# A causal convolution's halo across chunks in a Mamba-style kernel: three columns copied by VectorE, the halo made by GpSimd

## What was changed

VectorE no longer computes `edge`. Once per pair of tiles it copies the last three columns of both tiles from PSUM into a new buffer `tail`. In slot 14 of the step GpSimd multiplies `tail` by the taps for all eight tiles in one instruction (128 x 8 x 3 x 3), adds the bias in one, and sums the shifted parts in two more. ScalarE's tanh, which overwrites the PSUM bank, waits for the copy in place of the edge. The small statistics tiles become slices of one tile.

```diff
--- before.py
+++ after.py
@@ -152,7 +152,8 @@
         xn = sb("xn", P, TB, D)
         rnt, rnt_gate = sb("rnt", P, KD, T), sb("rnt_gate", P, KD, T)
         kept = sb("kept", P, KEPT, 4, TB)
-        edge = sb("edge", P, ET, TAPS - 1)
+        edge, tail = sb("edge", P, ET, TAPS - 1), sb("tail", P, ET, TAPS - 1)
+        tail_taps = sb("tail_taps", P, ET, TAPS - 1, TAPS - 1)
         hv = sb("hv", P, 2, 2, T)
         x = sb("x", P, ET, T)
         low = sb("low", P, T)
@@ -180,8 +181,9 @@
         top8 = sb("top8", P, TB, TOP)
         stat6 = sb("stat6", P, TB, 6)
         mvx, mvz, mvh, mvo = (sb(f"mv{n}", P, TB, 2) for n in "xzho")
-        small = {n: sb(f"s_{n}", P, TB) for n in
-                 ("varx", "ms", "r2", "varz", "rz", "nz", "varh", "rh", "nh", "nmx", "se", "rs", "ts", "varo", "ro", "no")}
+        of_chunk = ("varx", "ms", "r2", "varz", "rz", "nz", "varh", "rh", "nh", "nmx", "se", "rs", "ts", "varo", "ro", "no")
+        stats = sb("stats", P, len(of_chunk), TB)
+        small = {n: stats[:, k] for k, n in enumerate(of_chunk)}
 
 
         bank = stack.enter_context(nc.psum_tensor("bank", [P, 2, SPAN], F32))
@@ -222,7 +224,8 @@
         rnt_stored = loads_of("rnt_stored", "norm", 1)
         win_loaded = [loads_of(f"win_loaded{k}", "prep", 2) for k in range(2)]
         in_done, xin_ready = signal("in_done", "prep", ET), signal("xin_ready", "prep", PAIRS)
-        conv_done, edge_ready = signal("conv_done", "prep", ET), signal("edge_ready", "prep", ET)
+        conv_done = signal("conv_done", "prep", ET)
+        tail_ready, edge_ready = signal("tail_ready", "prep", PAIRS), signal("edge_ready", "prep", 1)
         th_ready, x_ready = signal("th_ready", "prep", PAIRS), signal("x_ready", "prep", PAIRS)
         low_done, low_ready = signal("low_done", "prep", 1), signal("low_ready", "prep", 1)
         bc_done, bc_ready = signal("bc_done", "prep", 1), signal("bc_ready", "prep", 1)
@@ -632,6 +635,24 @@
                                     minus_mean_times(now[:, 3], mvx, now[:, 2])
                                     minus_mean_times(now[:, 1], mvx, now[:, 0]).then_inc(s_ready.sem, 1)
                             if "prep" in jobs_now:
+                                if s == 14:
+                                    if v := due(pool, tail_ready, t, PAIRS):
+                                        pool.wait_ge(tail_ready.sem, v)
+                                    if v := due(pool, conv_done, t, ET):
+                                        pool.wait_ge(conv_done.sem, v)
+                                    width = TAPS - 1
+                                    before_taps = taps[:, :, 0:width].unsqueeze(3).to_broadcast([P, ET, width, width])
+                                    link(times(tail_taps[:], tail[:].unsqueeze(2).to_broadcast([P, ET, width, width]),
+                                               before_taps))
+                                    link(nc.gpsimd.tensor_tensor(edge[:], tail_taps[:, :, 0],
+                                                                 cbias[:].unsqueeze(2).to_broadcast([P, ET, width]),
+                                                                 ALU.add))
+                                    for k in range(1, width):
+                                        part = edge[:, :, 0:width - k]
+                                        last = nc.gpsimd.tensor_tensor(part, part, tail_taps[:, :, k, k:width], ALU.add)
+                                        if k < width - 1:
+                                            link(last)
+                                    last.then_inc(edge_ready.sem, 1)
                                 for eh in range(2):
                                     if s == 21 + 2 * eh:
                                         part = slice(eh * HALF, (eh + 1) * HALF)
@@ -788,8 +809,8 @@
                                             act.wait_ge(conv_done.sem, v)
                                         if v := due(act, x_ready, t, p - 1):
                                             act.wait_ge(x_ready.sem, v)
-                                        if v := due(act, edge_ready, t, 2 * p + 2):
-                                            act.wait_ge(edge_ready.sem, v)
+                                        if v := due(act, tail_ready, t, p + 1):
+                                            act.wait_ge(tail_ready.sem, v)
                                         nc.scalar.activation(pair_bank(p)[:],
                                                              hv[:, p % 2].rearrange("p e t -> p (e t)"),
                                                              ACT.Tanh).then_inc(th_ready.sem, 1)
@@ -1003,26 +1024,24 @@
                                         got = pair_bank(p)[:, e * T:(e + 1) * T]
                                         if v := due(dve, xin_ready, t, p + 1):
                                             dve.wait_ge(xin_ready.sem, v)
-                                        if v := due(dve, edge_ready, t - 1, et + 1):
+                                        if v := due(dve, edge_ready, t - 1, 1):
                                             dve.wait_ge(edge_ready.sem, v)
-
-                                        def bias_over(width):
-                                            return cbias[:, et:et + 1].to_broadcast([P, width])
 
                                         def weighed(to, of, k, onto):
                                             return nc.vector.scalar_tensor_tensor(
                                                 out=to, in0=of, scalar=taps[:, et, k:k + 1], in1=onto, op0=ALU.mult,
                                                 op1=ALU.add)
 
-                                        tail = TAPS - 1
-                                        fresh = (i + 2) % PER_BATCH == 0
-                                        link(weighed(row[:, 0:tail], got[:, 0:tail], tail, bias_over(tail) if fresh else halo))
+                                        width = TAPS - 1
+                                        if (i + 2) % PER_BATCH == 0:
+                                            halo = cbias[:, et:et + 1].to_broadcast([P, width])
+                                        link(weighed(row[:, 0:width], got[:, 0:width], width, halo))
+                                        if e:
+                                            pair = pair_bank(p).rearrange("p (e t) -> p e t", e=2)
+                                            copied(tail[:, 2 * p:2 * p + 2], pair[:, :, T - width:]).then_inc(
+                                                tail_ready.sem, 1)
                                         for k in range(TAPS - 1):
                                             reach = TAPS - 1 - k
-                                            part = halo[:, 0:reach]
-                                            done = weighed(part, got[:, T - reach:], k, part if k else bias_over(reach))
-                                            if k == TAPS - 2:
-                                                done.then_inc(edge_ready.sem, 1)
                                             last = weighed(row[:, reach:], got[:, 0:T - reach], k, row[:, reach:])
                                             if k < TAPS - 2:
                                                 link(last)
```

## What the kernel has to compute

```python
def attn(resid, ...):                       # resid: (2, 2048, 512), E = 1024 channels, N = 16 states
    rn = resid * rsqrt(mean(resid * resid) + EPS) * norm_w
    skip, x_in = rn @ W_skip, rn @ W_in
    conv = conv_general_dilated(x_in, conv_w, window_strides=(1,), padding=[(3, 0)],
                                feature_group_count=E)
    x = silu(conv + conv_b)
    delta = softplus(x @ W_delta_1 @ W_delta_2 + b_delta_2)
    Bm, Cm, A = x @ W_B, x @ W_C, -exp(A_log)
    # for each time step l: h = h * exp(delta_l * A) + (delta_l * x_l) * B_l;  y_l = sum_n h * C_l
    return resid + ((y + x * W_D) * silu(skip)) @ W_out

x = x + layernorm(attn(layernorm(x), ...))
x = x + layernorm(ffn(layernorm(x), ...))   # a router over 64 experts, top 8, biases of the experts
```

## The kernel as it stood

| | |
|---|---|
| Time, median of 3 runs | 2380.44 us (2377.85 to 2384.84) |
| Profiled execution, its own time | 2379.91 us |
| Its span in the trace | 2378.0 us |
| TensorE busy | 1958.7 us (82%) |
| GpSimd busy | 1913.5 us (80%) |
| VectorE busy | 1795.4 us (75%) |
| ScalarE busy | 1669.1 us (70%) |
| Convolution over rows of 253 to 255 columns, VectorE | 384 instructions, 181.5 us |
| Scans, four groups on VectorE | 1254.5 us |
| `hc` and `operand` products, GpSimd | 1205.0 and 454.5 us |

### One profiled run, no edit

How to read it: one execution, slowest core, us unless ns; L and a number is a source line. 1 busy time by engine, 2 the same in 40 slices (tenths; PEclk the granted TensorE clock), 3 DMA queues, 4 the chain that set the end, 5 groups by cost and what they waited for, 6 DMA issues and landing times. The chain is left out here.

```text
span 2378.0 us, 35550 instructions
## 1 busy us (share of the span) xinstructions
PE 1958.7 (82%) x11717; PEld 1584.2 (67%) x11717; DVE 1795.4 (75%) x3105; ACT 1669.1 (70%) x3276; POOL 1913.5 (80%) x1192
## 2 busy tenths in 40 slices
PE   5577777898889898898889898898889988797883
PEld 3456666777667676777667686776667776666551
DVE  3377877798697977888697977889697887887522
ACT  2368686877769685787779686786868687787421
POOL 1279898898789797989879897998879898999512
PEclk9988988999999999999999999999999999999996
DMA  4555556665747565674657556574757646555320
GB/s 159 169 178 182 189 177 215 201 216 157 225 151 239 180 215 183 203 229 150 210 175 235 196 186 215 185 228 148 232 169 222 194 154 207 181 183 160 120 71 18
DMA packets 239281, 434.31 MB, mean 183 GB/s; under 512 B 19134, under 2 KB 135418, under 8 KB 239098
## 3 DMA queue, kind: packets, MB, share of 16 engines
q1 hardware_dynamic: 239098, 432.04, 56.9%
HBM read 347.57 MB, written 84.41 MB: 182 GB/s over the span
## 5 line engine op out<-in xcount | busy, mean ns | idle before, releaser
L608 POOL TENSOR_TENSOR hc<-h,c_all 128x1024 f32<-128x1024 f32 x512 | 1205.0, 2365 | 219.5 <-DVE h L953 160.0
L953 DVE TENSOR_TENSOR_SCAN h<-operand,carry,bank 128x512 f32<-128x512 f32 x480 | 597.1, 1271 | 174.1 <-PE bank L1129 142.7
L1134 PE MATMUL y_sum<-ident,hc 128*128 128x128 f32 x4096 | 624.7, 281 | 13.0 <-POOL hc L608 12.7
L1129 PE MATMUL bank<-ident,u_t 128*128 128x128 f32 x2560 | 417.3, 288 | 243.2 <-DVE h L953 219.7
L722 ACT ACTIVATE u_t<-dx_t,b_t 128x256 f32<-128x256 f32 x1280 | 575.0, 499 | 0.5 <-PE bank L1129 0.5
L1129 PEld LDWEIGHTS bank<-ident,u_t 128*128 128x128 f32 x2560 | 312.4, 148 | 375.1 <-issue 240.2
L1134 PEld LDWEIGHTS y_sum<-ident,hc 128*128 128x128 f32 x4096 | 506.1, 146 | 79.8 <-issue 50.2
L592 POOL TENSOR_TENSOR operand<-dx_q,b_all 128x1024 f32<-128x1024 f32 x192 | 454.5, 2367 | 11.0 <-DMA b_all<-bc_dram 11.0
L703 ACT ACTIVATE bank<-delta_q,neg_a 128x512 f32<-128x512 f32 x384 | 262.5, 684 | 263.1 <-DVE h L953 262.7
L703 ACT ACTIVATE operand<-delta_q,neg_a 128x512 f32<-128x512 f32 x640 | 432.9, 714 | 0.0
L953 DVE TENSOR_TENSOR_SCAN h<-bank,carry,operand 128x512 f32<-128x512 f32 x288 | 354.9, 1270 | 33.1 <-POOL operand L592 16.4
(11 more groups left out here) (124 smaller groups left out, 2009.3 us busy)
## 6 DMA issues: line engine op xcount, KB each, us to landing
c_all<-bc_dram SPq DMA_DIRECT2D x256, 512.0 KB, 4.3
b_all<-bc_dram SPq DMA_DIRECT2D x192, 256.0 KB, 5.2
win<-in_L_attn_W_in SPq DMA_DIRECT2D x64, 512.0 KB, 5.7
wskip<-in_L_attn_W_skip SPq DMA_DIRECT2D x64, 512.0 KB, 6.2
x_dram<-x SPq DMA_DIRECT2D x64, 256.0 KB, 4.5
delta_dram<-delta SPq DMA_DIRECT2D x32, 512.0 KB, 7.3
dx_dram<-dx SPq DMA_DIRECT2D x32, 512.0 KB, 7.3
delta_q<-delta_dram SPq DMA_DIRECT2D x32, 512.0 KB, 5.8
```

Source lines behind the costliest of these rows:

```text
L608: nc.gpsimd.tensor_tensor(hc[:, number % 3], h[:, number % 3], c_all[:, j % 2, s % 2:s % 2 + 1].to_broadcast([P, 2, SPAN]), ALU.mult).then ...
L953: nc.vector.tensor_tensor_scan(h[:, number % 3, q], first, second, start, ALU.mult, ALU.add).then_inc(scan_done.sem, 1)
L1129: last = transpose(bank[:, q, b * P:(b + 1) * P], u_t[:, j % 2, b, q * P:(q + 1) * P], ident[:])
L1134: return matmul(to, lhsT=of, rhs=ident[:], is_transpose=True, start=start, stop=stop, skip_group_check=True)
```

## Forecast, written ahead of the run

The prediction took VectorE to bound the convolution and GpSimd the stretch around slot 14; 16 x (2.3 saved - 1.35 added) = 15 us less gave 2365 us, range 2347 to 2384 us.

## Measured

Change in run time: -1.6%.

The changed kernel took 2341.93 us (median of 4 runs, 2339.68 to 2345.54), the kernel before 2379.14 us beside it: a ratio of 0.9844, 95% interval 0.983 to 0.9858. That is 37 us less, 2.3 us in each of the 16 steps with a scan.

The account below looks back on a forecast made before the run.

Parts of the forecast that it names:

- the term that was too small: VectorE-bound convolution stretch: moving 24 edge instructions a step off VectorE, less four tail copies, was counted as 2.3 us a step.
- this discount: Late in the VectorE-bound stretch: net 2.9 us a step counted as only 2.3, because GpSimd has little slack left there.
- the claim that GpSimd's new work lies on the path in full: Around slot 14, taken as GpSimd-bound: four chained small instructions add an estimated 1.35 us a step, all on the path.
- 1.35: GpSimd's four added instructions: 0.45 us for the 72-column one plus 3 x 0.3 us, per step.
- The price of an overlapped instruction: VectorE's convolution: each 0.22 us edge instruction costs 0.13 us between starts, so 24 give back 3.1 us a step, not 5.3.
- where 0.05 us had been taken: VectorE's four tail copies a step: the next instruction starts 0.05 us after each, as behind the carry copy; 0.2 us.
- GpSimd runs back to back there, so it sets the pace: Around slot 14: GpSimd's instructions follow without pause (2.38 us from 1112.44, next at 1114.90), so it bounds that stretch.
- The strongest rival: Buffers and TensorE absorb VectorE's saving, GpSimd's work stays: 2410 us worst, about 2395 if a third arrives; slower by over 0.3%: 0.12.

## Review

### Why the gain was twice as large as forecast

**The cause of the gain, and the term that was too small.** The kernel is faster because VectorE, which sets the pace while it convolves, no longer makes the halo there: 24 small instructions a step are replaced by four copies. The forecast took 2.9 us a step off the VectorE-bound stretch and then booked only 2.3, because GpSimd seemed to have little slack late in it. With the halo work of GpSimd left out of the changed kernel (its result then lacks the halo), so that only VectorE's relief acts, the kernel took 2327.49 us against 2381.04 us: 3.2 us a step. Two steps of the forecast failed: this discount, and the claim that GpSimd's new work lies on the path in full because GpSimd sets the pace where it is put in. The 0.9 us a step between 2.3 and 3.2 is 14 us of the 22 us by which the forecast missed. By the starts of VectorE's instructions in one profiled execution of either kernel, 0.4 us of it is the discount (the stretch of the convolution is 2.7 us shorter on the mean, not 2.3), 0.4 us lies in the slot behind the convolution, which the forecast had put at nothing, and 0.1 us in the rest of the step. The other 8 us are GpSimd's work, which cost 0.85 us a step and not 1.35.

**The price of an overlapped instruction was right.** The argument was that an edge instruction of 0.22 us costs only the 0.13 us until the next one starts. In the kernel before, the timeline of VectorE in a convolution slot shows it:

```profile
1066.39 0.47 DVE L1013 SCALAR_TENSOR_TENSOR hv<-pair_bank,taps,hv 128x254 f32<-128x254 f32 x1
1066.90 0.22 DVE L1013 SCALAR_TENSOR_TENSOR edge<-pair_bank,taps,edge 128x1 f32<-128x1 f32 x1
1067.04 0.47 DVE L1013 SCALAR_TENSOR_TENSOR hv<-pair_bank,taps,hv 128x255 f32<-128x255 f32 x1
1067.43 2.45 DVE L953 TENSOR_TENSOR_SCAN h<-bank,carry,operand 128x512 f32<-128x512 f32 x2
```

The last edge instruction starts at 1066.90 and the next instruction at 1067.04, 0.14 us later; the one for two columns was followed after 0.13 us. Three such starts less are 0.40 us a tile; the changed kernel saves 0.39 us in the slot of a pair's first tile, and 0.31 us in the second one's, where the copy of the tail was put in. That copy delays the next instruction by 0.08 us, where 0.05 us had been taken. Four pairs give 4 x 0.70 = 2.8 us, and the stretch of the convolution went from 53.75 to 51.0 us in the steps where nothing else disturbs it. By durations (24 x 0.22 = 5.3 us) it would have been twice that. The Trainium skill says, in "VectorE: DVE Perf Modes", section "The DRAIN you can't avoid", that a next operation which is not held starts before the one in front of it has drained; the trace agrees, with 0.13 us between starts against a duration of 0.22 us.

**GpSimd did not take the saving back in that stretch.** Late in the convolution of the kernel before, GpSimd does run almost without a pause, from 1084.11 to 1101.6 us, and this is what the discount was for. But it works from the results of VectorE's scans, so when the scans come earlier its products do too, and in the convolution stretch it had stood idle for them five times, 8.0 us in all (from 1044 to 1098 us in the kernel before). Where no other wait disturbs the step, the stretch is shorter by the whole 2.75 us.

**A further gain was not foreseen: TensorE's clock behind the convolution.** A step has 32 slots, and the convolution ends in slot 10. TensorE stands idle while VectorE finishes the last pair, because the scans free its output bank late. That pause shrank from 5.2 to 4.5 us, and behind it the granted clock is at half (0.50). The kernel before, timeline of TensorE (the bracket is the idle time before it):

```profile
1640.09 1.08 PE L1129 MATMUL bank<-ident,u_t 128*128 128x128 f32 x4 [5.19 <-DVE h L953]
1640.97 1.06 PE L1134 MATMUL y_sum<-ident,hc 128*128 128x128 f32 x4
1641.82 1.91 PE L1269 MATMUL pair_bank<-x,wd 128*128 128x256 f32 x4
1643.53 1.06 PE L1129 MATMUL bank<-ident,u_t 128*128 128x128 f32 x4
1644.38 1.04 PE L1134 MATMUL y_sum<-ident,hc 128*128 128x128 f32 x4
```

The changed kernel, the same place in the same step:

```profile
1609.96 1.08 PE L1148 MATMUL bank<-ident,u_t 128*128 128x128 f32 x4 [4.50 <-DVE h L974]
1610.84 1.06 PE L1153 MATMUL y_sum<-ident,hc 128*128 128x128 f32 x4
1611.69 1.67 PE L1288 MATMUL pair_bank<-x,wd 128*128 128x256 f32 x4
1613.20 0.60 PE L1148 MATMUL bank<-ident,u_t 128*128 128x128 f32 x4
1613.63 0.60 PE L1153 MATMUL y_sum<-ident,hc 128*128 128x128 f32 x4
```

Four products of 128x128 take 1.06 us at the lower of the two levels (1.2 GHz) and 0.60 us at the upper (2.4 GHz). In the kernel before, the granted clock is 0.50 from 1640 to 1644.9 us and 0.94 in the 3.1 us behind; in the changed one it is 0.50 from 1609.9 to 1611.7 us, 0.57 to 1613.2 us and 1.00 behind. So in the kernel before the half-clock work reaches into the turn (transposition) of inputs that the scan of slot 12 waits for (1643.53), and in the changed one it ends before it (1613.20). From slot 11 to slot 12 it took 4.65 to 4.86 us in each of 13 steps before; after, it took 4.25 us or less in 8 and 4.86 us in 5. On the mean that is 0.36 us a step, 6 us in all.

The longer pause does not always bring the longer slot. In the kernel before with the small tiles alone laid out anew, VectorE's work and the pause of 5.19 us are unchanged, and yet one step has this:

```profile
967.26 1.09 PE L1130 MATMUL bank<-ident,u_t 128*128 128x128 f32 x4 [5.19 <-DVE h L954]
968.14 1.06 PE L1135 MATMUL y_sum<-ident,hc 128*128 128x128 f32 x4
968.99 1.58 PE L1270 MATMUL pair_bank<-x,wd 128*128 128x256 f32 x4
970.41 0.60 PE L1130 MATMUL bank<-ident,u_t 128*128 128x128 f32 x4
```

Over the profiled executions of all six kernels, the slot took 4.4 us or less in 5 of 39 steps of the three kernels with the longer pause (5.0 to 5.2 us), and in 27 of 39 steps of the three with the shorter one (4.3 to 4.5 us). The means are 4.72 and 4.41 us. So the shorter pause goes with an earlier upper clock on the mean, worth about 0.3 us a step, and the 0.36 us of the two kernels compared is partly chance. The Trainium skill's "TensorE: Matmul & The Clock Gate", Part 1, calls half rate the state after idleness, which activity releases; the trace agrees, 1.06 us a group after the pause and 0.60 us later. That the shorter pause is what shortens the slow work is read from the traces and was not tried by itself.

**GpSimd's work cost less than forecast: 0.64 to 0.85 us a step, not 1.35.** It cost 0.64 us when the four instructions for the halo were added to the kernel before (2388.76 against 2381.04 us) and 0.85 us as the difference between the changed kernel and the one without them. Two things were wrong. The four instructions take 1.17 us, not 1.35. And "GpSimd runs back to back there, so it sets the pace" does not follow. In the kernel before, TensorE was just as full in that stretch (one window of the profile: us, then the busy us of TensorE's matmuls, its weight loads, VectorE, ScalarE and GpSimd, the granted clock, the DMA share and GB/s):

```profile
1103.00:1137.00 34.00, 33.73 (x222) 28.79 (x221) 28.28 (x41) 28.73 (x56) 33.51 (x18) 1.00 0.60 185
```

TensorE was busy for 33.73 of 34 us and GpSimd for 33.51. The scans waited five times for TensorE's `bank` there, 5.2 us in all, and never for GpSimd; the only wait in which GpSimd takes part is its own for a scan, 1.5 us. The four instructions added to the kernel before put GpSimd about 1.1 us further behind the scans from slot 14 on, as the starts of its products show, while slots 12 to 23 take 43.76 us as against 43.77. The buffers of `h` and `hc` hold the lag.

It is paid in slots 27 to 29, where VectorE then waits for `operand`, the scan's input that GpSimd makes. The scans of slots 27 and 29 in the kernel before:

```profile
1026.30 2.46 DVE L953 TENSOR_TENSOR_SCAN h<-bank,carry,operand 128x512 f32<-128x512 f32 x2
1032.70 2.46 DVE L953 TENSOR_TENSOR_SCAN h<-bank,carry,operand 128x512 f32<-128x512 f32 x2 [1.17 <-POOL operand L592]
```

The same two with the four instructions added:

```profile
1030.94 2.46 DVE L973 TENSOR_TENSOR_SCAN h<-bank,carry,operand 128x512 f32<-128x512 f32 x2 [0.66 <-POOL operand L596]
1037.90 2.46 DVE L973 TENSOR_TENSOR_SCAN h<-bank,carry,operand 128x512 f32<-128x512 f32 x2 [1.39 <-POOL operand L596]
```

In five of the steps, every second one from the fifth to the thirteenth, no load is awaited at the end. There the time from slot 23 to the next slot 0 went from 29.22 to 30.37 us by this addition, and it is 30.43 us in the changed kernel: the whole 1.17 us, only later than where it was put in. The steps in between end with a wait of 5.6 us and more of TensorE for the load of `dx_q`, the next scan's input (in the kernel before, one of them):

```profile
PE pair_bank L1184 <- DMA dx_q<-dx_dram: 5.6, 1, 5.6
```

There the same stretch took 38.14 us in the kernel before and 38.37 us in the changed one, and the four instructions made it 0.5 to 0.7 us longer in the two comparisons that differ by them alone. These differences are not clear of chance: with the small tiles alone laid out anew, the stretch took 37.4 us, 0.8 us less with no work taken away. What is plain is that not every step pays: two of the 16 executions of the four instructions stand ahead of the first scan, which began no later (first copy of `carry` at 132.8 us with them and without), and in the third step the stretch took 27.36 us in both. Whether the steps that wait for the load pay less too stays open. With the four instructions three times, the stretch from slot 12 to 23 grows by 1.2 us on the mean; the kernel took 30 us more for about 42 us of added work, and the five steps without the load's wait paid all of it (2.7 us from slot 12 to the next slot 0).

**The sum.** Forecast: 16 x (2.3 - 1.35) = 15 us. Measured: 3.2 us for VectorE's relief less 0.85 us for GpSimd's work is 2.3 us a step, 37 us. The direction held, and so did the price of VectorE's instructions by the distance of their starts; the discount on it had no ground, a gain of about 0.3 us was not foreseen, and GpSimd's work is neither paid where it stands nor, on the whole, in full. All of these misses lie to the cautious side. The strongest rival, in which the saving is absorbed by buffers and GpSimd's work stays in full (2395 to 2410 us), had it the wrong way round: the saving arrived in full and a part of the added work did not reach the time. Laying out the small statistics tiles as slices of one tile, tried alone, changed nothing that can be seen (ratio 1.0006, 0.9992 to 1.002).

### What to carry to other kernels

Price a short instruction between others by the distance of the starts around it, not by its duration, and where its engine goes from it straight into the next link of the chain, book that price in full. An engine that runs back to back is the limit only where somebody waits for it: look for the waits on its results. Here another engine was as full in the same window, and small work added was held by the buffers until the next point at which a result of GpSimd was awaited. In the five steps where no load was awaited there, it was paid in full. When a stretch shortens, see whether TensorE's pause in it shortens too, since the half-clock work behind the pause may then shrink as well, and compare several executions before you put a number on it.

### What was unexpected of the hardware

A TensorE pause of 4.3 to 4.5 us instead of 5.0 to 5.2 us was followed by a slot of 4.4 us or less in 27 of 39 steps instead of 5 of 39, with the granted clock back at its upper level about two groups of products earlier. After pauses of one and the same length the slot took anything from about 4.1 to 4.86 us. On GpSimd 128x72 with both inputs broadcast took 0.32 us against 0.20 us for 128x2: a small instruction there is mostly a fixed cost, and with all eight tiles in each instruction the halo takes GpSimd 1.17 us a step.
